# A routing chain placed between single products by tables, and six experts' weights loaded a stage early

## The chip, the cores and the metric

One Trainium2 core runs the whole program: one launch, 22,844 instructions on TensorE (matmul), VectorE, ScalarE, GpSimd and SyncE, each with its own in-order queue, tied together by semaphores that the program writes by hand. The metric is the device time of one execution in microseconds, lower is better. In the profile's rows PE is TensorE, PEld its weight loads, DVE is VectorE, ACT is ScalarE, POOL is GpSimd and SP is SyncE. A "q" behind an engine's name is its queue's own work, such as issuing a DMA.

## The reference

Four decoder layers on x of 4 batches x 512 tokens x 128 features, each a gated cross-attention to 77 context tokens and a gated feed-forward block, both on the layer-normed x. What matters here is the end of layer 2 and layer 3:

```python
# layer 2's feed-forward: 32 experts of width 64, the 6 best per token, and a shared one of width 128
out = jnp.einsum('teh,te->th', y, combine) + shared_out
# layer 3's "cross-attention": per batch, the context tokens serve as both weight matrices
h = jnp.einsum('eth,efh->etf', x, w1); g = gelu(h); out = jnp.einsum('etf,efh->eth', g, w2)
# layer 3's feed-forward: 64 experts of width 384, the 8 best per token, 160 places per expert, and a shared expert
w_topk, idx_topk = jax.lax.top_k(gates, TOPK)              # gates: softmax of x @ wg.T
rank = jnp.arange(A) - starts[se]; valid = rank < CAPACITY  # place in the expert's buffer, in token order
buf = jnp.zeros((NUM_EXPERTS, CAPACITY, H)).at[se, rank].set(x[st], mode='drop')
out = einsum(x1 * silu(x2), expert_w2)                     # of buf, per expert
combined = jnp.zeros((T, H)).at[st].add(y * weight)        # y: the token's rows of out
```

## The kernel before

Two stages are concerned; a barrier of all engines stands between stages, and x stays in on-chip memory throughout (`g.x`).

`mixture_and_last_layer` (instructions `mx_...`) computes layer 2's experts and everything of layer 3 that comes ahead of its routed experts. Its work is cut into units. A unit is 128 rows of hidden features for one batch of 512 tokens: a gate product (L637) into `ps_g`, ScalarE's silu, an up product (L639) into `ps_u`, VectorE's product of both ("part", L958), a pick product (L644) that spreads the routing weights of the unit's two experts into `ps_c`, VectorE's product with it ("hidden", L962), and a down product (L675) that adds into `sum_t` one unit later. Each mixture batch has 17 units; the first (i = 0) is the shared expert, which has no pick. After the four batches come 12 units of layer 3's shared expert, three for each batch. There is one `ps_c`, so the pick product of a unit waits until VectorE has made the hidden product of the unit before.

During batch b's units the engines also route batch b + 1 for layer 2 (`route`, VectorE: softmax, eight best, weights, a split into three bf16 parts), and carry a chain of steps for batch a = b - 1 through layer 3. The chain of batch 3 runs in the 12 last units. The steps are "back" (turn the batch's sum, add it to x, statistics; GpSimd makes the reciprocal root with a pow, L990, and the shift, L996), "turn", "hidden" and "output" (the two context products with a gelu between, add, statistics, pow), "last" (turn the normed rows), "logits", "best" and "picked" (VectorE's eight best of 64 experts), "ranks" (TensorE's prefix sums), "slots" (VectorE: place in the experts' buffers). Two dictionaries, `LOOSE` for batches 0 to 2 and `TIGHT` for batch 3, give a unit to each step; all engines share them, and each engine does its part at the end of that unit's own instructions.

When a batch's slots are there, GpSimd scatters its rows to the experts' buffers in HBM: 32 indirect DMAs (L1008), one for each of 4 tiles of 128 tokens and each of 8 choices. The rows are eight copies of a token's normed x and weights, made by ScalarE. GpSimd's queue has, for each batch a: the pow after "back", ten scatters of batch a - 1, the pow after "output", the other 22.

`run_experts` (`ex_...`) follows when all scatters have landed. Expert by expert it loads 576 KB of weights into a ring of 8, turns and multiplies up to 160 rows, and scatters the weighted results to `chosen`. At its end 16 tiles of 128 tokens are summed: each loads eight rows per token (512 KB; a ring of nine places that lies over the ring of weights), TensorE sums every second tile and VectorE the others, the result goes to one of four places of `done`, and ScalarE's queue stores it. A place of `done` is written again when its store has landed.

Of the kernel before, what the change touches and what calls it, by code (L numbers as in the profile page):

```python
# [17 lines left out]
ALU = mybir.AluOpType  # L18
# [22 lines left out]
HALF = CAP // 2  # L41
LN_EPS = 1e-5
# [385 lines left out]
def mixture_and_last_layer(nc, g, gate, ctx_gate, last_gate):  # L428
# [10 lines left out]
    with stage(nc) as ctx:  # L439
# [69 lines left out]
        SOFT_1, SOFT_2, BEST, WEIGHTS, SPLIT = 2, 3, 4, 8, 11  # L509
# [21 lines left out]
        def chain_at(k):  # L531
# [4 lines left out]
        LOOSE = {"back": 1, "turn": 3, "hidden": 4, "output": 6, "last": 9, "logits": 10, "best": 11, "picked": 13, "ranks": 15,  # L536
                 "slots": 16}
        TIGHT = {"back": 1, "turn": 2, "hidden": 3, "output": 4, "last": 5, "logits": 6, "best": 7, "picked": 8, "ranks": 9,
                 "slots": 10}

        def at(k):

            a, i = chain_at(k)
            steps = LOOSE if a < BATCH - 1 else TIGHT
            return a, [n for n, v in steps.items() if v == i and a >= 0]

        @block.tensor
        def _(pe):
# [73 lines left out]

            turn_next(0)
            route_logits(0)
            turn_weights(0)
            for k in range(UNITS + 1):
                if k < UNITS:
# [9 lines left out]
                    nc.tensor.matmul(ps_g[s][:, :], wg[:, u, :], xs, start=True, stop=True).then_inc(gate_made, 1)  # L637
                    after(pe, part_made, k - 1)
# [13 lines left out]
                    a, now = at(k)  # L652
                    if "back" in now:
                        turn_back(a, turn)
                    if "turn" in now:
                        context_turn(a)
                    if "hidden" in now:
                        context_hidden(a)
                    if "output" in now:
                        context_output(a)  # L660
                    if "last" in now:
                        last_turn(a)
                    if "logits" in now:
                        last_logits(a)
                    if "ranks" in now:
                        ranks(a)
# [14 lines left out]
        def _(act):  # L681
# [58 lines left out]

            keep_next(0)
            exponentials(0)
            keep_weights(0)
            for k in range(UNITS + 1):
                a, now = at(k)
                if k < UNITS:
                    b, i, n, u = unit(k)
# [3 lines left out]
                    if i == 0 and b >= 1:  # L751
                        keep_delta(b - 1)
# [7 lines left out]
                    if "back" in now:  # L760
                        act.wait_ge(x_added, a + 1)
                        normalised(a, cx_xn[:, :, :], cx_xn_made, 2 * a + 1)
                    if "turn" in now:
                        context_keep(a)
                    if "hidden" in now:
                        context_gelu(a)
                    if "output" in now:
                        act.wait_ge(cx_added, a + 1)
                        last_normalised(a)
                    if "last" in now:  # L770
                        last_keep(a)
                        copy_x(a, 0)
                    if "logits" in now:
                        last_exponentials(a)
                        copy_x(a, 1)
                    if "best" in now:
                        copy_x(a, 2)
                    if "picked" in now:
                        copy_x(a, 3)
                    if "ranks" in now:  # L780
                        copy_weights(a)
# [3 lines left out]
        def _(dve):  # L785
# [71 lines left out]
            def route(b, i):  # L857
                if i in (SOFT_1, SOFT_2):
                    route_softmax(b, i - SOFT_1)
                elif 0 <= i - BEST < TPB:  # L860
                    route_best(b, i - BEST)
                elif 0 <= i - WEIGHTS < 3:
                    route_weights(b, i - WEIGHTS)
                elif i == SPLIT:
                    route_split(b)
# [79 lines left out]
            normalise(0)  # L945
            for i in range(N):
                route(0, i)
            dve.wait_ge(before_made, 1)
            for k in range(UNITS):
                b, i, n, u = unit(k)  # L950
                s = k % 2
                if i == 0 and b + 1 < BATCH:
                    normalise(b + 1)
                dve.wait_ge(silu_made, k + 1)
                dve.wait_ge(up_made, k + 1)
                after(dve, summed, k - 1)
                shared = b >= BATCH or u >= PAIRS
                nc.vector.tensor_tensor((hidden if shared else part)[:, s, :], ps_u[s][:, :], act_out[:, s, :], ALU.mult).then_inc(part_made, 1)  # L958
                if not shared:
                    dve.wait_ge(part_made, k + 1)  # L960
                    dve.wait_ge(comb_made, b * PAIRS + u + 1)
                    nc.vector.tensor_tensor(hidden[:, s, :], ps_c[:, :], part[:, s, :], ALU.mult).then_inc(hidden_made, 1)  # L962
                a, now = at(k)
# [10 lines left out]
                if "slots" in now:  # L974
                    last_slots(a)
                if b > BATCH and i == 1:
# [8 lines left out]
        def _(pool):  # L985
# [26 lines left out]
            EARLY = 10  # L1012
            for a in range(BATCH):
                rstd(a, 2 * a + 1)
                if a == 0:
                    pool.wait_ge(g.zeroed, g.zero_count)
                if a >= 1:
                    scatter(a - 1, 0, EARLY)
                rstd(a, 2 * a + 2)
                if a >= 1:  # L1020
                    scatter(a - 1, EARLY, TPB * K3)
# [6 lines left out]
def run_experts(nc, g, weights, gate, out_dram):  # L1028
# [5 lines left out]
    GOT = RING * 3 * F // K3  # L1034
    TURN = ((0, 1), (2,), (3,), (4,))
    BACK = ((0,), (1,), (2,), (3, 4))
    with stage(nc) as ctx:
# [6 lines left out]
        w_flat = sb("w", [P, RING * 3 * F * P])  # L1044
        w = w_flat[:, :].rearrange("p (r c d) -> p r c d", r=RING, c=3 * F)
        got = w_flat[:, :].rearrange("p (r k d) -> p r k d", r=GOT, k=K3)
# [7 lines left out]
        done = sb("done", [P, 4, D])  # L1054
# [13 lines left out]
        block = ctx.enter_context(nc.Block())  # L1068

# [8 lines left out]
        def _(sp):  # L1078
            for e in range(E3):
# [6 lines left out]
                after(sp, t_made, e - RING + 1)  # L1086
                sp.dma_start(w[:, e % RING, :, :], weights[e, :, :, :]).then_inc(w_loaded[e % RING], 16)
# [3 lines left out]
            for t in range(TILES):  # L1091
# [6 lines left out]
                sp.dma_start(got[:, t % GOT, :, :], chosen_t[t, :, :, :]).then_inc(got_loaded[t % GOT], 16)  # L1098

        @block.tensor  # L1100
        def _(pe):
            for e in range(-1, E3 + 2):
# [10 lines left out]
                if within(e, E3):  # L1113
                    q, i = divmod(e, GROUP)
                    pe.wait_ge(w_loaded[e % RING], (e // RING + 1) * 16)
# [1097 lines left out]
```

## Time and profile before

| | us |
|---|---|
| three runs | 1507.4, 1509.57 (median), 1509.85 |
| the profiled execution | 1511.17 |
| its span, first to last instruction | 1508.9 |
| span outside | 2.3 |
| mean granted TensorE clock, share of full speed | 0.931 |

Times in rows count from the start of the span. The mixture stage begins at about 938 us, its first gate product is at 953.57, and the experts' stage begins at 1287.6. The profiler took one execution, 1.6 us above the median of the three runs.

### The profile page before, as it was taken

The numbers are of one execution on the slowest core, as the hardware profiler recorded it, in microseconds if no ns is written. First come the engines' busy times: TensorE is split into PE (matmuls) and PEld (weight loads), VectorE is DVE, ScalarE is ACT, GpSimd is POOL, SyncE is SP. The second block draws the span as 40 slices with busy tenths as digits, with TensorE's granted clock in tenths as the row PEclk, the third lists the DMA queues.
The fourth block names the chain that finished last, engine by engine and source line by source line (L and its number), as shares of the span: only waits on it lengthen the run. The fifth ranks groups of instructions, "written<-read, shape, count | busy, mean of one in ns | idle before, by whom it ended". The sixth has DMA issues, their size and how long they took to land. (4 is left out here: it accounts for less than half of the span.)

```text
span 1508.9 us, 22844 instructions
## 1 busy us (share of the span) xinstructions
PE 1301.1 (86%) x7398; PEld 898.9 (60%) x7398; DVE 910.8 (60%) x2060; ACT 710.9 (47%) x1860; POOL 648.6 (43%) x706
## 2 busy tenths in 40 slices
PE   2997999999999999589986998798988870799994
PEld 2786457557547547468843786343444330799994
DVE  5775767777776875667745675667674540244443
ACT  2564467467557547356622564235444440344440
POOL 4453653872782782621104121000356567255550
PEclk9998999999999999779986999899999995799997
DMA  6930000000000000000000000000011100777866
GB/s 231 415 134 1 0 1 2 1 1 2 1 1 2 1 1 2 1 1 1 1 1 0 1 1 1 1 1 0 27 58 53 42 27 5 263 289 282 291 225 258
DMA packets 42395, 99.03 MB, mean 66 GB/s; under 512 B 8534, under 2 KB 24634, under 8 KB 41640
## 3 DMA queue, kind: packets, MB, share of 16 engines
q1 hardware_dynamic: 31272, 83.36, 14.7%
q0 software_dynamic: 8704, 13.17, 2.6%
q8 instruction: 61, 1.00, 0.3%
q10 hardware_dynamic: 2304, 1.05, 0.2%
q14 instruction: 54, 0.44, 0.1%
HBM read 67.06 MB, written 35.23 MB: 68 GB/s over the span
## 5 line engine op out<-in xcount | busy, mean ns | idle before, releaser
L1439 PE MATMUL moh_banks<-sb_moh_wp,moh_x_t 128*128 128x512 f32 x480 | 221.2, 603 | 3.6 <-ACT moh_prod L1515 3.2
L1684 DVE TENSOR_TENSOR moh_prod<-moh_banks,moh_gated 128x1024 f32<-128x1024 f32 x96 | 117.0, 1219 | 57.0 <-PE moh_banks L1439 45.0
L1439 PEld LDWEIGHTS moh_banks<-sb_moh_wp,moh_x_t 128*128 128x128 f32 x480 | 87.1, 192 | 96.9 <-issue 83.6
L1008 POOL DMA_INDIRECT buffers<-mx_rows,mx_slot_u x128 | 125.6, 981 | 40.4 <-issue 40.4
L1201 DVE TENSOR_TENSOR ex_hid<-ex_ps,ex_sil 128x480 f32<-128x480 f32 x64 | 42.1, 658 | 137.0 <-PE ex_ps L1120 114.0
L1120 PE MATMUL ex_ps<-ex_x_t,ex_w 128*128 128x160 f32 x768 | 117.2, 303 | 0.5 <-DMA ex_w<-in_l_experts 0.5
L1515 ACT ACTIVATE moh_prod<-moh_banks,moh_gated 128x64 f32<-128x64 f32 x384 | 83.9, 329 | 67.1 <-PE moh_banks L1439 41.6
L1674 DVE TENSOR_REDUCE moh_ntop<-moh_banks 128x1 f32<-128x512 f32 x120 | 77.2, 685 | 62.8 <-PE moh_banks L1377 62.5
L1732 POOL TENSOR_TENSOR moh_half<-moh_spread 128x640 f32<-128x640 f32 x32 | 50.3, 1582 | 142.6 <-DVE moh_spread L1666 142.6
L1120 PEld LDWEIGHTS ex_ps<-ex_x_t,ex_w 128*128 128x128 f32 x768 | 108.4, 193 | 1.0 <-DMA ex_w<-in_l_experts 0.9
L1524 ACT ACTIVATE moh_probs<-moh_banks,moh_ntop 128x512 f32<-128x512 f32 x120 | 81.7, 687 | 47.5 <-DVE moh_ntop L1674 47.5
L1233 POOL DMA_INDIRECT chosen<-ex_out,ex_rows x80 | 79.1, 988 | 31.5 <-POOL ex_pad_p L1231 18.4
L958 DVE TENSOR_TENSOR mx_part<-mx_ps_u,mx_act_out 128x512 f32<-128x512 f32 x64 | 44.2, 690 | 75.6 <-PE mx_ps_u L639 39.2
L750 ACT ACTIVATE mx_act_out<-mx_ps_g 128x512 f32<-128x512 f32 x80 | 47.2, 594 | 85.6 <-PE mx_ps_g L637 85.4
L1754 POOL TENSOR_TENSOR moh_total<-moh_total,moh_prod 128x512 f32<-128x512 f32 x64 | 84.2, 1316 | 7.1
L990 POOL TENSOR_TENSOR norm<-norm,consts 128x4 f32<-128x4 f32 x8 | 8.2, 1030 | 166.6 <-DVE norm L878 148.1
L1390 PE MATMUL moh_banks<-consts,moh_probs 128*128 128x128 f32 x512 | 70.1, 279 | 2.5 <-DVE moh_prod L1684 1.6
L637 PE MATMUL mx_ps_g<-mx_x_t,sb_moe_wg 128*128 128x512 f32 x136 | 71.3, 606 | 0.0
L1377 PE MATMUL moh_banks<-moh_k_t,moh_q_t 64*128 64x256 f32 x480 | 68.9, 401 | 2.1 <-ACT moh_probs L1524 2.1
L1543 ACT COPY moh_p_t<-moh_banks 128x512 f32<-128x512 f32 x128 | 68.8, 597 | 4.1 <-PE moh_banks L1390 4.1
L639 PE MATMUL mx_ps_u<-mx_x_t,sb_moe_wu 128*128 128x512 f32 x136 | 70.7, 602 | 0.0
L675 PE MATMUL mx_sum_t<-mx_hidden,sb_moe_wd 128*128 128x512 f32 x136 | 70.6, 600 | 0.0
(394 smaller groups left out, 3026.4 us busy)
## 6 DMA issues: line engine op xcount, KB each, us to landing
ex_w<-in_l_experts SPq DMA_DIRECT2D x64, 576.0 KB, 6.9
chosen<-zero_rows SPq DMA_DIRECT2D x16, 512.0 KB, 14.8
ex_w<-chosen SPq DMA_DIRECT2D x16, 512.0 KB, 7.5
buffers<-no_tokens SPq DMA_DIRECT2D x10, 772.0 KB, 23.6
ex_rows<-buffers SPq DMA_DIRECT2D x16, 482.5 KB, 4.0
sb_moh_wp<-in_moh_wp SPq DMA_DIRECT2D x1, 3840.0 KB, 18.5
buffers<-mx_rows,mx_slot_u POOLq DMA_INDIRECT x128, 2.4
chosen<-ex_out,ex_rows POOLq DMA_INDIRECT x80, 4.7
```

The lines of the kernel that those rows point to most:

```text
L637: nc.tensor.matmul(ps_g[s][:, :], wg[:, u, :], xs, start=True, stop=True).then_inc(gate_made, 1)
L639: nc.tensor.matmul(ps_u[s][:, :], wu[:, u, :], xs, start=True, stop=True).then_inc(up_made, 1)
L675: nc.tensor.matmul(sum_t[:, :], w["moe_wd" if b < BATCH else "l3_wd"][:, u, :], hidden[:, (k - 1) % 2, :], start=i == 0, stop=i == n - 1). ...
L1008: nc.gpsimd.indirect_dma_start(g.buffers[:, :], bass.IndirectOffsetOnAxis(ap=slot_u[:, s, j, k:k + 1], axis=0), rows[:, s, j, k, :], None, ...
L1120: last = nc.tensor.matmul(bank[s][:, c, :], w[:, e % RING, first + c, :], x_t[:, q % 2, i * CAP:(i + 1) * CAP], start=True, stop=True)
L1233: nc.gpsimd.indirect_dma_start(g.chosen[:, :], bass.IndirectOffsetOnAxis(ap=rows[:, q % RG, n, D:D + 1].bitcast(U32), axis=0), out[:, n, : ...
L1439: nc.tensor.matmul(banks[:, e, :], x_t[:, b % 2, j, :], w["moh_wp"][:, kind * ME + e, :], start=True, stop=True).then_inc(projected, 1)
L1515: last = nc.scalar.mul(prod[:, m % 2, 0, h * MD:(h + 1) * MD], banks[:, 0, h * MD:(h + 1) * MD], gated[:, j, 1 if kind == 0 else 0, h, 0:1])
L1524: nc.scalar.activation(probs[:, u % 4, :], score_bank(u)[:, :], ACT.Exp, bias=ntop[:, u % 4:u % 4 + 1], accum_out=sums[:, q, h:h + 1]).the ...
L1674: nc.vector.tensor_reduce(ntop[:, u % 4:u % 4 + 1], score_bank(u)[:, :], AX.X, ALU.max, negate=True).then_inc(topped, 1)
L1684: nc.vector.tensor_tensor(prod[:, s, e:e + width, :].rearrange("p e (h d) -> p e h d", h=MH), banks[:, e:e + width, :].rearrange("p e (h d ...
L1754: nc.gpsimd.tensor_tensor(dst, dst, prod[:, s, e, :], ALU.add).then_inc(summed, 1)
```

## The change

The chain's steps get one table per engine (`PE_AT`, `ACT_AT`, `DVE_AT`, and `..._AT_END` for batch 3). An entry names a unit and a place in it: after the gate, up or down product on TensorE; ahead of a unit's own instructions ("first") or behind them ("after") on the others. "Slots" of batches 0 to 2 comes in unit 13, not 16; of batch 3 ahead of unit 9's product, not behind unit 10's. GpSimd scatters choice by choice instead of tile by tile; the first four scatters read rows that need no copies, so the wait for copies comes behind them. Its queue now has 12 scatters of batch a - 1 ahead of the pow after "back", 8 between the two pows, 12 behind. VectorE's routing of the next batch is spread differently (`BEST`, `WEIGHTS`, `SPLIT`). SyncE loads the weights of experts 0 to 5 at the start of the mixture stage, into the space of a weight of layer 0 (`moh_wp`) that is not read any more; places 0 to 5 of the ring lie there from then on. The final sums are written into `g.x` itself, and the wait for a store goes.

```diff
+        PE_AT = {"back": (1, "gate"), "turn": (3, "down"), "hidden": (4, "up"), "output": (5, "up"), "last": (8, "up"),
+                 "logits": (9, "gate"), "ranks": (13, "gate")}
+        PE_AT_END = {"back": (1, "gate"), "turn": (3, "up"), "hidden": (3, "down"), "output": (4, "up"), "last": (6, "up"),
+                     "logits": (6, "down"), "ranks": (9, "gate")}
+        ACT_AT = {"back": (2, "after"), "turn": (3, "after"), "hidden": (4, "after"), "output": (7, "after"), "last": (8, "after"),
+                  "copy 0": (9, "after"), "logits": (10, "after"), "copy 1": (10, "after"), "copy 2": (11, "after"),
+                  "copy 3": (12, "after"), "weights": (13, "after")}
+        ACT_AT_END = {"back": (2, "after"), "turn": (3, "after"), "hidden": (4, "first"), "output": (6, "after"), "last": (6, "after"),
+                      "logits": (7, "first"), "copy 0": (8, "after"), "copy 1": (8, "after"), "copy 2": (9, "after"),
+                      "copy 3": (9, "after"), "weights": (9, "after")}
+        DVE_AT = {"back": (1, "after"), "output": (5, "after"), "logits": (9, "after"), "best": (10, "after"), "picked": (11, "after"),
+                  "slots": (13, "after")}
+        DVE_AT_END = {"back": (1, "first"), "output": (4, "first"), "logits": (7, "first"), "best": (8, "first"),
+                      "picked": (8, "first"), "slots": (9, "first")}
...
-        SOFT_1, SOFT_2, BEST, WEIGHTS, SPLIT = 2, 3, 4, 8, 11
+        SOFT_1, SOFT_2, BEST, WEIGHTS, SPLIT = 2, 3, (4, 6), (7, 8, 12), 14
...
+        block.sync(g.load_experts)
...
                     nc.tensor.matmul(ps_g[s][:, :], wg[:, u, :], xs, start=True, stop=True).then_inc(gate_made, 1)
+                    chain_step(k, "gate")
...
+                    chain_step(k, "up")
...
+                if k < UNITS:
+                    chain_step(k, "down")
...
-                    pool.wait_ge(copied, (a + 1) * 2 * TPB)
...
-                    j, k = divmod(n, K3)
+                    k, j = divmod(n, TPB)
+                    if n == TPB:
+                        pool.wait_ge(copied, (a + 1) * 2 * TPB)
...
+            FIRST, SECOND = 12, 20
             for a in range(BATCH):
+                if a == 1:
+                    pool.wait_ge(g.zeroed, g.zero_count)
+                if a:
+                    scatter(a - 1, 0, FIRST)
                 rstd(a, 2 * a + 1)
...
+                if a:
+                    scatter(a - 1, FIRST, SECOND)
                 rstd(a, 2 * a + 2)
...
+                if a:
+                    scatter(a - 1, SECOND, TPB * K3)
...
-                after(sp, t_made, e - RING + 1)
-                sp.dma_start(w[:, e % RING, :, :], weights[e, :, :, :]).then_inc(w_loaded[e % RING], 16)
+                if e >= EARLY:
+                    after(sp, t_made, e - RING + 1)
+                    sp.dma_start(w(e), weights[e, :, :, :]).then_inc(w_loaded[e % RING], 16)
...
-                    after(act, out_stored[t % 4], t // 4 * 16)
-                    nc.scalar.copy(done[:, t % 4, :], ps_1[n % 2][:, 0, 0:D]).then_inc(sum_kept, 1)
+                    nc.scalar.copy(g.x[:, t, :], ps_1[n % 2][:, 0, 0:D]).then_inc(sum_kept, 1)
...
-                after(dve, out_stored[t % 4], t // 4 * 16)
-                nc.vector.tensor_tensor(done[:, t % 4, :], got[:, r, 0, :], g.x[:, t, :], ALU.add).then_inc(added, 1)
+                nc.vector.tensor_tensor(g.x[:, t, :], got(t)[:, 0, :], g.x[:, t, :], ALU.add).then_inc(added, 1)
...
+    def load_experts(sp):
+        for e in range(EARLY):
+            sp.dma_start(g.w_early[:, e, :, :], arrays["l3_experts"][e, :, :, :]).then_inc(g.w_early_loaded[e], 16)
```

## Rows read from the trace of the kernel before

**Rows 1.** Windows: busy us of each engine (instructions), TensorE's clock, DMA share, GB/s.

```profile
1237.00:1288.00 51.00, 3.62 (x10) 1.27 (x8) 4.67 (x17) 1.03 (x2) 35.03 (x38) 0.56 0.04 8
```

**Rows 2.** Timeline of GpSimd: start us, us, instruction, idle before and its releaser.

```profile
1193.36 1.04 POOL L990 TENSOR_TENSOR norm<-norm,consts 128x4 f32<-128x4 f32 x1 [11.23 <-DVE norm L878]
...
1195.37 1.04 POOL L1008 DMA_INDIRECT buffers<-mx_rows,mx_slot_u  x1 [0.54 <-issue]
...
1241.87 1.00 POOL L1008 DMA_INDIRECT buffers<-mx_rows,mx_slot_u  x1 [0.16 <-issue]
...
1281.51 0.97 POOL L1008 DMA_INDIRECT buffers<-mx_rows,mx_slot_u  x1 [0.30 <-issue]
```

**Rows 3.** Timeline of VectorE, mixture stage.

```profile
1176.90 0.09 DVE L919 MATCH_VALUE_LOAD mx_l_left<-mx_l_best,mx_l_soft 128x8 f32 x1
...
1180.01 0.68 DVE L958 TENSOR_TENSOR mx_part<-mx_ps_u,mx_act_out 128x512 f32<-128x512 f32 x1
...
1186.36 0.21 DVE L933 TENSOR_TENSOR mx_before<-mx_before,mx_taken 128x64 bf16<-128x64 bf16 x1
...
1189.60 0.18 DVE L942 CAST mx_slot_u<-mx_slot 128x32 uint32<-128x32 f32 x1
...
1191.00 0.74 DVE L884 SCALAR_TENSOR_TENSOR x<-mx_turn,tanh,x 128x512 f32<-128x512 f32 x1
...
1193.19 0.16 DVE L880 TENSOR_SCALAR mx_minus_mean<-mx_mv 128x4 f32<-128x4 f32 x1
...
1239.82 0.38 DVE L942 CAST mx_slot_u<-mx_slot 128x32 uint32<-128x32 f32 x1
```

**Rows 4.** TensorE's waits, mixture stage: us in total, times, longest.

```profile
PE mx_ps_c L644 <- DVE mx_hidden L962: 19.5, 14, 2.8
```

**Rows 5.** Timeline of ScalarE, mixture stage.

```profile
1141.69 1.28 ACT L721 ACT_TABLE_LOAD   x1
...
1194.77 1.65 ACT L706 ACTIVATE mx_cx_xn<-x,mx_shift,norm 128x128 f32<-128x128 f32 x4 [4.69 <-POOL mx_shift L996]
```

**Rows 6.** Windows of the last sums, columns as in rows 1.

```profile
1494.00:1498.00 4.00, 3.10 (x25) 2.97 (x26) 1.62 (x5) 0.28 (x2) 0.00 (x0) 1.00 1.04 411
1498.00:1502.00 4.00, 1.39 (x13) 1.20 (x11) 2.85 (x7) 0.40 (x2) 0.00 (x0) 1.00 0.65 228
```

**Rows 7.** Timeline of VectorE, the last sums.

```profile
1492.33 0.29 DVE L1222 TENSOR_TENSOR ex_done<-ex_w,x 128x128 f32<-128x128 f32 x1 [4.32 <-DMA out<-ex_done]
...
1504.36 1.14 DVE L1217 TENSOR_TENSOR ex_w<-ex_w 128x512 f32<-128x512 f32 x2
...
1505.86 0.29 DVE L1222 TENSOR_TENSOR ex_done<-ex_w,x 128x128 f32<-128x128 f32 x1
```

**Rows 8.** Timeline of TensorE, mixture stage; a float32 product shows as two matmuls (x2).

```profile
1005.77 1.02 PE L637 MATMUL mx_ps_g<-mx_x_t,sb_moe_wg 128*128 128x512 f32 x2
...
1143.67 1.02 PE L637 MATMUL mx_ps_g<-mx_x_t,sb_moe_wg 128*128 128x512 f32 x2
...
1146.46 1.02 PE L637 MATMUL mx_ps_g<-mx_x_t,sb_moe_wg 128*128 128x512 f32 x2
...
1158.53 1.91 PE L637 MATMUL mx_ps_g<-mx_x_t,sb_moe_wg 128*128 128x512 f32 x2
...
1188.42 1.02 PE L637 MATMUL mx_ps_g<-mx_l_xt,sb_l_wx 128*128 128x512 f32 x2
...
1196.47 1.12 PE L585 MATMUL mx_turn<-consts,mx_cx_xn 128*128 128x128 f32 x4 [3.15 <-ACT mx_cx_xn L706]
...
1202.45 1.02 PE L590 MATMUL mx_turn<-mx_cx_t,sb_ctx_t 128*77 128x512 f32 x2
```

**Rows 9.** The page's slices: DMA's busy share in tenths, 40 slices of the span.

```profile
DMA  6930000000000000000000000000011100777866
```

**Rows 10.** Timeline of TensorE, the experts' first products.

```profile
1293.28 3.57 PE L1120 MATMUL ex_ps<-ex_x_t,ex_w 128*128 128x160 f32 x12 [0.51 <-DMA ex_w<-in_l_experts]
```

**Rows 11.** The page's groups: all scatters of the mixture stage, busy, mean ns, idle before.

```profile
L1008 POOL DMA_INDIRECT buffers<-mx_rows,mx_slot_u x128 | 125.6, 981 | 40.4 <-issue 40.4
```

More of the change, by code:

```diff
@@ L41 @@
 HALF = CAP // 2
+EARLY = 6
 LN_EPS = 1e-5
@@ L534, in chain_at, with due @@
             return a, k - (a + 1) * N
[L536 to L541, printed above, removed]
+        PE_AT = {"back": (1, "gate"), "turn": (3, "down"), "hidden": (4, "up"), "output": (5, "up"), "last": (8, "up"),
[12 more added lines that the diff above has]
+                      "picked": (8, "first"), "slots": (9, "first")}
+        def due(k, place, table, table_at_end):
             a, i = chain_at(k)
-            steps = LOOSE if a < BATCH - 1 else TIGHT
-            return a, [n for n, v in steps.items() if v == i and a >= 0]
+            steps = table if a < BATCH - 1 else table_at_end
+            return a, [n for n, v in steps.items() if v == (i, place) and a >= 0]
+        block.sync(g.load_experts)
         @block.tensor
@@ L621, in ranks, with chain_step @@
                 last.then_inc(ranked, 1)
+            def chain_step(k, place):
+                a, now = due(k, place, PE_AT, PE_AT_END)
+                if "back" in now:
+                    turn_back(a, turn)
+                if "turn" in now:
+                    context_turn(a)
+                if "hidden" in now:
+                    context_hidden(a)
+                if "output" in now:
+                    context_output(a)
+                if "last" in now:
+                    last_turn(a)
+                if "logits" in now:
+                    last_logits(a)
+                if "ranks" in now:
+                    ranks(a)
             turn_next(0)
@@ L651, in _ @@
                             turn_weights(b + 1)
[L652 to L666, printed above, removed]
+                    chain_step(k, "up")
                     if b > BATCH and i == 1:
@@ L739, in copy_weights, with chain_step @@
                     nc.scalar.copy(rows[:, a % 2, j, 1:, D + 1:], rows[:, a % 2, j, 0:1, D + 1:].to_broadcast([P, K3 - 1, E3])).then_inc(copied, 1)
+            def chain_step(k, place):
+                a, now = due(k, place, ACT_AT, ACT_AT_END)
+                if "back" in now:
+                    act.wait_ge(x_added, a + 1)
+                    normalised(a, cx_xn[:, :, :], cx_xn_made, 2 * a + 1)
+                if "turn" in now:
+                    context_keep(a)
+                if "hidden" in now:
+                    context_gelu(a)
+                if "output" in now:
+                    act.wait_ge(cx_added, a + 1)
+                    last_normalised(a)
+                if "last" in now:
+                    last_keep(a)
+                if "logits" in now:
+                    last_exponentials(a)
+                for j in range(TPB):
+                    if f"copy {j}" in now:
+                        copy_x(a, j)
+                if "weights" in now:
+                    copy_weights(a)
             keep_next(0)
@@ L743, in _ @@
             keep_weights(0)
-            for k in range(UNITS + 1):
-                a, now = at(k)
+            for k in range(UNITS):
                 if k < UNITS:
+                    chain_step(k, "first")
                     b, i, n, u = unit(k)
@@ L759, in _ @@
                             keep_weights(b + 1)
[L760 to L781, printed above, removed]
+                    chain_step(k, "after")
+                    if i == 0 and b > BATCH:
+                        keep_delta(b - 1)
             keep_delta(2 * BATCH - 1)
@@ L943, in last_slots, with chain_step @@
                 assert l_done[0] == (a + 1) * L_CHAIN
[L945 to L963, printed above, removed]
+            def chain_step(k, place):
+                a, now = due(k, place, DVE_AT, DVE_AT_END)
                 if "back" in now:
```

74 lines of the change are left out of this document (49 added, 25 removed).

## The prediction

> **What bounds the kernel now.** I read the stages first. From 1237 to 1288 us TensorE is busy for 3.62 of 51 us and GpSimd for 35.03 [rows 1]: the experts' stage waits for GpSimd to issue scatters. GpSimd's own timeline comes next [rows 2]: the 32 scatters of the last batch (batch 3) start at 1241.87 and the last starts at 1281.51, so one takes (1281.51 - 1241.87) / 31 = 1.279 us, and nothing stands between them. Two things let them start, and they are nearly tied. The slot numbers of batch 3 are written at 1239.82 + 0.38 = 1240.20 [rows 3], and GpSimd was still issuing the scatters of batch 2 until just before 1241.87 (its idle time there is 0.16) [rows 2]. So a gain needs both earlier: GpSimd's previous scatters and the chain of steps that makes the slots. Batch 2's slots were made at 1189.60 + 0.18 = 1189.78 [rows 3], yet its first scatter went out at 1195.37, since the pow of batch 3's statistics stands ahead of it in GpSimd's queue, and that waited until 1193.36 for VectorE [rows 2].
>
> The pace of the units before that is TensorE's. Its waits in this stage [rows 4] name one culprit: the pick product waits for VectorE's `hidden`, 19.5 us in 14 waits. The reason is order within queues. In unit 1 ScalarE stops at the step "back", ahead of the next silu, until VectorE's add and statistics (1191.00 to 1193.35, 2.35 us [rows 3]) and GpSimd's pow and shift (1193.36 to 1194.77, 1.41 us [rows 2, 5]) are through. The silu is late, so `hidden` is, so the pick is.
>
> In the last stage I read the transfer rate: 411 GB/s up to 1498, then 228 [rows 6], while VectorE stands 4.32 us for a store of an earlier tile [rows 7].
>
> **The three batches that carry a chain.** A unit is 2.79 us (1143.67 to 1146.46 [rows 8]): three equal products and a pick of a quarter, so 0.86, 0.86, 0.22, 0.86. I walk the new queues from the gate product of unit 1 at 0, and write down only where the pick is late.
>
> - First chain batch (it also routes the next one). The turn now stands after the gate, so VectorE's add starts when `hidden` of unit 1 is done, at 3.75 (gate 0.86, four transposes about half of that, up 0.86 and a quarter of a microsecond until it can be read, two products 1.4), and ends at 6.1; pow and shift to 7.5. ScalarE has done silu 2 by then, but the routing's exponentials with their table load (1.28 [rows 5]) keep it until 8.45; four normalisations (1.65 [rows 5]) to 10.1; a table load, silu 3 and VectorE's two products (0.68 each [rows 3]) to 13.45. The pick of unit 4 is due at 12.4: 1.1 late. In unit 10 an exponential between two table loads makes it 0.4 at unit 12. "Picked" takes 1180.01 - 1176.90 = 3.11 us of VectorE [rows 3] in unit 11: 1.1 late at unit 13. "Slots" takes 1189.78 - 1186.36 = 3.42 us [rows 3]; in unit 16 it was followed by the shared unit, which has no pick; in unit 13 it is not, and the pick of unit 15 is 1.5 late. Sum 4.1. The slots are made at 49.6, the batch lasts 57.7.
> - Second. The scatters now stand ahead of the pow: first one 0.84 after the slots (slots, then the small add, then the start-up seen before 1195.37), 12 x 1.279 = 15.35, so the pow starts at 49.6 + 0.84 + 15.35 - 57.7 = 8.1, not 6.1. That is 2.0 us of new wait on GpSimd, and 1.15 more on TensorE: 5.25.
> - Third (no routing). The pow is again at 8.1, the context turn waits 2.5; then 0.4, 1.1 and 0.4: 4.4.
>
> Sum 13.8 in place of 19.5: 5.7. After one of the old waits the clock was granted at its lower level (1.91 us for a gate of two matmuls, 1158.53, against 1.02 [rows 8]); two such products cost 1.7, which I take as gone. **7.4** saved of the 182.65 us from 1005.77 to 1188.42 [rows 8]. Bounds: 0 if VectorE's bursts cost as much as the old waits, 14 if half of mine are hidden.
>
> **The tail.** G is the gate of unit 1 of the last layer, 1188.42 before. Then, from G to the end of the last scatter, it took 1281.51 + 0.97 - 1188.42 = 94.1. Now: batch 2's slots at G - 7.75, 0.84 and 15.35 for twelve scatters, so the pow starts at G + 8.45 although VectorE has its input at G + 3.85, and the context turn at G + 8.45 + 1.41 + 1.65 + 0.1 = G + 11.6. Before it was at 1196.47, G + 8.05 [rows 8]: this step becomes 3.5 us later. TensorE waits 4.3 us there (3.15 before), so I keep the lower clock behind it, as from 1196.47 to 1202.45 [rows 8]. From there to the slots it took 1240.20 - 1196.47 = 43.7. The compact tables walk so, from the turn at 0, each instruction as long as its kind is in the old tail: turn, copy and hidden product 4.5; table load and gelu 5.35; output product 7.95; add and statistics 10.3; pow 11.75 (GpSimd has ended its eight scatters at 9.05); ScalarE after silu 6 at 13.5, normalisations 15.15; turn and copy 16.45; logits 17.6; subtract and exponential 19.0; table load, silu 7 and its product 21.65; add of a finished batch 0.74 and best 1.05, then picked 26.45; a product 27.1; slots 30.4. So the slots are at G + 42.0, the first scatter 0.84 later, and 31 x 1.279 + 0.97 = 40.6 end at G + 83.5. **10.6** saved. The remaining twelve scatters of batch 2 end at G + 39, so GpSimd is free in time. Bounds: 13.6 with the clock at its upper level throughout, 7 if one more of these steps catches a unit's wait.
>
> Copies of x and weights: ScalarE's seven-row copies end before the slots in both tables, and the first four scatters read row 0, which needs none; nothing.
>
> **Early weights.** Six loads go out at the stage's start, on a queue with nothing behind them there, and in slices where the DMA is empty [rows 9]; nothing. They take the place of the first experts' loads, but the first product there waited only 0.51 for a weight, the rest for its rows [rows 10]: **0.5**; 0 to 1.5 (if the rows land sooner with less behind them).
>
> **Sums in place.** The nine-deep ring of loads is as deep as before. 228 x 4 = 912 KB moved after 1498, at 411 at most 2.2 us, so the loads end at 1499.9, at the latest 1500.2 [rows 6]. VectorE, no longer held by stores (4.32 [rows 7]), then has only the last tile to do, 1.79 (1504.36 to 1506.15), and ends its last add at about 1502 instead of 1506.15 [rows 7]; the store behind it is the same. **4.0**; 2 to 4.5.
>
> **Sum.** 7.4 + 10.6 + 0.5 + 4.0 = 22.5. The profiled execution took 1511.2 (span 1508.9, 2.3 around it), so 1488.7; the median of the runs is 1.6 below that execution, so 1487.1. I say 1487.
>
> **A rule against it.** Scatters now run beside units that they did not run beside. All 128 of them had 125.6 busy and 40.4 idle, 1.297 us each [rows 11], most of them beside a working VectorE, so I see no price. The Trainium skill (SBUF — State Buffer, Who interferes with whom) says that VectorE instructions with two inputs in SBUF, or in a two-port mode, and GpSimd's reads or descriptor writes shut each other out for a whole instruction. By that rule the scatters would stretch, which is the last rival below; so far the trace does not bear it out.
>
> **Rivals.**
> - *VectorE's bursts eat the middle* (0.2). Picked in 11, slots in 13 and split in 14 come within four units whose picks all wait for `hidden`. For it: the first two bursts are each longer than a unit's spare 1.4 us (2.79 less two products). Against it: three late picks of at most 1.5 are already counted. Without the 7.4: 1494.5.
> - *The waits vanish* (0.2). The pow is not late by the twelve scatters since the units run slower than I walk, the clock stays up in the tail, half the middle waits go: 3.0 + 6.9 more, 1477.
> - *The end is bound by the transfers* (0.07). If stores that start earlier only push the loads back, the 4.0 is 1 and the time 1490.
> - *Scatters stretch beside VectorE* (0.02), the other side. Place: the twelve ahead of the pow. If each waits for one 0.68 instruction, the pow is 8.2 us later in two batches and in the tail, 24.6 in all: 1511.7. It decides from 0.62 us for each scatter; the mean of all 128 is 0.02 above that of the tail's 32.
>
> **Chances.** Forecast 0.5, rivals 0.2, 0.2, 0.07, 0.02; 0.01 left. The first two rivals with their bounds set the range: 1477 to 1498. A change under 0.2%, 3 us, is what this kernel's measurement can't tell from none; it needs the whole middle and most of the tail to fail: faster 0.95, same 0.03, slower 0.02.
>
> **What would show it.** TensorE's waits for `hidden` at about 14 us in place of 19.5; GpSimd's pow standing directly behind the twelfth scatter in two batches and in the tail, and a TensorE wait of about 4 us at the context turn; batch 3's first scatter at about 1224 behind an idle GpSimd, the last ending near 1264; no wait for a store in the last stage and the last add within 3 us of the last load. I am wrong if the pow comes before the twelfth scatter ends, or if picks wait more than now.

## The result, and the profile after

The changed kernel took 1485.45 us (median of 4 runs, 1484.57 to 1486.17) against 1509.71 (4 runs, 1507.4 to 1510.74): ratio 0.9841, 95% interval [0.9824, 0.9858]. 1487 was forecast. Its profiled execution took 1486.17 us with a span of 1484.1, 24.8 less than before.

I cut both traces at the same events: the first product of the stage, the gate product of unit 1 of the first batch that carries a chain, the same of the last layer (G), the end of the last scatter, the first product of the experts, the end of the last add.

| us | before | after | difference | forecast |
|---|---|---|---|---|
| start of the stage | 953.57 | 952.53 | -1.0 | 0 |
| first batch | 52.2 | 53.4 | +1.2 | 0 |
| middle, three batches | 182.65 | 172.30 | -10.35 | -7.4 |
| tail, G to the last scatter's end | 94.06 | 81.93 | -12.1 | -10.6 |
| last scatter to first expert product | 10.80 | 10.79 | 0.0 | -0.5 |
| experts and sums | 212.87 | 210.40 | -2.5 | -4.0 |

The forecast time is 1.6 us above the measured one, but its terms are not as near: the middle and the tail gave 4.5 us more than forecast, the weights and the sums 2.0 less, and the stretches together gave 24.8 where 22.5 was forecast. That the time came out so near is in part luck, as misses of both signs offset each other. The start of the stage lay between 950.42 and 955.26 in all 14 profiles of this study, so its -1.0 is spread.

TensorE's waits from 960 to 1270 us (total, times, longest), against [rows 4]:

```profile
PE mx_ps_c L675 <- DVE mx_hidden L1001: 8.3, 11, 1.3
PE mx_turn L598 <- ACT mx_cx_xn L725: 6.7, 3, 3.7
```

The pick waits 8.3 us for `hidden` instead of 19.5. The second line is the price: the context turn waits 1.0, 2.0 and 3.7 us in the three batches whose pow stands behind scatters. Before, it waited only in the tail, 3.15 us [rows 8].

GpSimd's timeline, against [rows 2]:

```profile
1170.48 0.19 POOL L1031 TENSOR_TENSOR mx_pad_p<-mx_pad_p 128x1 f32<-128x1 f32 x1 [10.49 <-issue]
1171.19 1.00 POOL L1036 DMA_INDIRECT buffers<-mx_rows,mx_slot_u  x1 [0.52 <-issue]
...
1185.28 0.97 POOL L1036 DMA_INDIRECT buffers<-mx_rows,mx_slot_u  x1 [0.30 <-issue]
1186.25 1.07 POOL L1017 TENSOR_TENSOR norm<-norm,consts 128x4 f32<-128x4 f32 x1
...
1214.42 1.07 POOL L1036 DMA_INDIRECT buffers<-mx_rows,mx_slot_u  x1 [0.30 <-issue]
1218.81 0.19 POOL L1031 TENSOR_TENSOR mx_pad_p<-mx_pad_p 128x1 f32<-128x1 f32 x1 [3.32 <-issue]
1219.52 1.00 POOL L1036 DMA_INDIRECT buffers<-mx_rows,mx_slot_u  x1 [0.53 <-issue]
...
1259.16 0.97 POOL L1036 DMA_INDIRECT buffers<-mx_rows,mx_slot_u  x1 [0.30 <-issue]
```

Batch 2's scatters start at 1171.19, 7 us ahead of G (1178.20) instead of 7 us behind it. The pow at 1186.25 has no idle time in front: it stands directly behind the twelfth scatter, 4 us after VectorE had its input ready. 3.32 us of idle time then lie ahead of the last batch: here GpSimd waits for the slots, and no longer the slots for GpSimd.

TensorE around that pow and at the experts' start, against [rows 8] and [rows 10]:

```profile
1178.20 1.02 PE L667 MATMUL mx_ps_g<-mx_l_xt,sb_l_wx 128*128 128x512 f32 x2
...
1189.39 0.66 PE L598 MATMUL mx_turn<-consts,mx_cx_xn 128*128 128x128 f32 x4 [3.69 <-ACT mx_cx_xn L725]
1191.42 1.91 PE L603 MATMUL mx_turn<-mx_cx_t,sb_ctx_t 128*77 128x512 f32 x2
...
1269.68 0.90 PE L1150 MATMUL ex_ps_x<-consts,ex_rows 128*128 128x128 f32 x3 [44.14 <-DMA ex_rows<-buffers]
1270.92 3.54 PE L1162 MATMUL ex_ps<-ex_x_t,sb_moh_wp 128*128 128x160 f32 x12 [0.34 <-ACT ex_x_t L1197]
```

Behind the 3.69 us wait a product takes 1.91 us instead of 1.02, the lower of the two levels of the clock. At the experts' start the wait for a weight is gone, but the product is no earlier: it stands behind the rows.

The end: windows (columns as in [rows 6]), and VectorE, against [rows 7]:

```profile
1472.00:1476.00 4.00, 3.41 (x31) 3.22 (x30) 2.23 (x5) 0.27 (x1) 0.00 (x0) 1.00 1.05 407
1476.00:1480.00 4.00, 0.34 (x4) 0.15 (x2) 3.25 (x9) 0.27 (x1) 0.00 (x0) 1.00 0.68 231
```
```profile
1477.80 1.15 DVE L1258 TENSOR_TENSOR sb_moh_wp<-sb_moh_wp 128x512 f32<-128x512 f32 x2 [0.54 <-DMA sb_moh_wp<-chosen]
...
1479.53 1.14 DVE L1258 TENSOR_TENSOR sb_moh_wp<-sb_moh_wp 128x512 f32<-128x512 f32 x2
...
1481.03 0.29 DVE L1262 TENSOR_TENSOR x<-sb_moh_wp,x 128x128 f32<-128x128 f32 x1
```

No wait for a store is left; at 1477.80 VectorE waits for a load, that of tile 14, and does tile 15 right behind it. By the trace the load of tile 14 landed at 1477.78 and that of tile 15 at 1479.18, so VectorE takes up tile 15 only 0.35 us after its load: the loads set nearly all of the end.

### The profile page after: what moved, and what is told of

Read it like the earlier page. It is cut to its first block and busy times, and to the rows that moved or that the text cites. A ratio compares the mean times of both kernels' runs of the same rounds, so it can differ in the third digit from the quotient of the medians.

```text
span 1484.1 us, 22824 instructions
## 1 busy us (share of the span) xinstructions
PE 1296.3 (87%) x7398; PEld 896.5 (60%) x7398; DVE 910.9 (61%) x2060; ACT 711.0 (48%) x1860; POOL 649.3 (44%) x706
## 5 line engine op out<-in xcount | busy, mean ns | idle before, releaser
L1162 PE MATMUL ex_ps<-ex_x_t,sb_moh_wp 128*128 128x160 f32 x576 | 88.4, 304 | 0.3 <-ACT ex_x_t L1197 0.3
L1162 PEld LDWEIGHTS ex_ps<-ex_x_t,sb_moh_wp 128*128 128x128 f32 x576 | 81.7, 194 | 0.7 <-issue 0.7
L1430 PEld LDWEIGHTS moh_banks<-consts,moh_probs 128*128 128x128 f32 x512 | 54.8, 140 | 25.8 <-issue 21.6
```

Source lines behind the costliest of these rows:

```text
L1162: last = nc.tensor.matmul(bank[s][:, c, :], w(e)[:, first + c, :], x_t[:, q % 2, i * CAP:(i + 1) * CAP], start=True, stop=True)
L1430: last = nc.tensor.transpose(turn_p[i % 2][:, c, :], probs[:, i % 4, c * P:(c + 1) * P], g.ident)
```

## The experiments

Each kernel is the changed one with the edit shown, timed in 5 rounds; ratios are to the kernel before. The stage times come from each one's profile, cut as in the table above.

**Sums through `done` again.** The four separate tiles come back, with their waits for the stores.

```diff
-                nc.vector.tensor_tensor(g.x[:, t, :], got(t)[:, 0, :], g.x[:, t, :], ALU.add)
+                after(dve, out_stored[t % 4], t // 4 * 16)
+                nc.vector.tensor_tensor(done[:, t % 4, :], got(t)[:, 0, :], g.x[:, t, :], ALU.add)
```

> The changed kernel, but with its end sums again written to four separate tiles, each held until its store of four tiles ago has landed; all else as changed. Theory from the trace after: the sums in place gave 2.4 us (from the first load to the last add 29.9 us before, 27.55 us after), so this kernel takes 1485.45 + 2.4 = about 1487.9 us, and its end shows VectorE's waits for stores again. Prediction's own term: 4.0 us, so 1489.5. Rival: the transfers bound the end either way, 0 to 1 us, 1485.5 to 1486.5.

Measured: 1489.1 us, ratio 0.9868 [0.9853, 0.9883]. Experts and sums take 213.24 us (210.40 with the sums in place), middle and tail are unchanged to 0.02 us. VectorE's waits:

```profile
DVE ex_done L1265 <- DMA out<-ex_done: 7.7, 4, 3.9
```

So the sums in place are worth 2.8 us by the traces, 3.6 by the medians, whose intervals overlap a little: between the theory and the prediction's 4.0. The rival (0 to 1) falls by the trace, as this stretch is 209.8 to 210.6 us in nine profiles with the sums in place and the same split of tiles.

**No early weights.** The six loads move back into the experts' stage (`EARLY = 0`, the ring of loads for the sums still nine deep).

> The changed kernel, but with all experts' weights loaded when the expert stage begins, none during the mixed stage. Theory: the first expert product waits for its rows, not for its weights (10.79 us behind the last scatter, against 10.80 before), so the early loads give nothing there: 0.0 us, 1485.5. Prediction's own term: 0.5 us, so 1486.0 with a wait of about 0.5 us for weights at the first expert product. Rival: the six early loads disturb the first batch of the mixed stage (three products at the lower clock at 952.5 to 958.7, about 1.2 us more than before): without them that batch gives 1.2 us back, 1484.3.

Measured: 1485.88 us, 0.9848 [0.9834, 0.9863]. From the last scatter to the first expert product 10.74 us (10.79 with them):

```profile
1270.52 3.57 PE L1162 MATMUL ex_ps<-ex_x_t,ex_w 128*128 128x160 f32 x12 [0.52 <-DMA ex_w<-in_l_experts]
```

The 0.52 us wait for a weight is back and costs nothing, as other waits cover that time. The first batch takes 53.25 us without the loads, so they did not lengthen it: the rival falls.

**Ten scatters ahead of the pow.**

```diff
-            FIRST, SECOND = 12, 20
+            FIRST, SECOND = 10, 18
```

> The changed kernel, but with 10 scatters instead of 12 ahead of a batch's first pow, and 8 again between the two pows. Theory: the pow has its inputs at 1069.5, 1128.4 and 1182.1 and runs behind the 12th scatter at 1071.62, 1130.13 and 1186.25, so it is 2.1, 1.8 and 4.2 us late; two scatters fewer bring it forward by 2.1, 1.8 and 2.56 us. TensorE's waits at the context turn fall from 1.0, 2.0 and 3.7 us to 0, 0.2 and 1.1, and the last batch's scatters start 2.6 us earlier within the tail, as GpSimd stands idle for 3.3 us ahead of them. Sum: 1.0 + 1.8 + 2.6 = 5.4 us faster than the changed kernel, about 1480. Rival: what TensorE doesn't wait at the context turn it waits later, for VectorE's product of the next units, and GpSimd's own chain of 32 scatters sets the tail: 0 to 1 us, 1484.5 to 1485.5.

Measured: 1477.93 us, 0.9790 [0.9776, 0.9804], faster than the changed kernel (0.9841 [0.9824, 0.9858]). Middle 169.06 us (-3.2), tail 78.04 (-3.9). The theory's mechanism held, and the tail gave more than its 2.6, as the context turn's wait fell from 3.7 to 1.1 us and no product ran at the lower clock behind it. GpSimd now has no gap at the tail's first scatter:

```profile
1181.18 1.05 POOL L1017 TENSOR_TENSOR norm<-norm,consts 128x4 f32<-128x4 f32 x1
1193.01 1.05 POOL L1017 TENSOR_TENSOR norm<-norm,consts 128x4 f32<-128x4 f32 x1
1212.55 0.23 POOL L1031 TENSOR_TENSOR mx_pad_p<-mx_pad_p 128x1 f32<-128x1 f32 x1
```

**Eight scatters ahead** (`FIRST, SECOND = 8, 16`).

> The changed kernel with 8 scatters ahead of the first pow and 8 between the two. Theory: with 10 the pows of the middle already wait for their inputs (0.46 and 0.82 us), so the middle stays at 169 us; in the tail the pow would run 1.6 us earlier than with 10, but GpSimd then stands idle for about 1 us ahead of it, and as its 32 scatters and two pows fill the time up to the tail's first scatter, that idle time is added: 0.5 to 1 us slower than with 10, 1478.5 to 1479. Rival: the routing chain sets the tail with 10 still: 1.6 us faster, 1476.3.

Measured: 1479.3 us, 0.9798 [0.9785, 0.9812]. By the time alone it can't be told from ten. In the trace the middle is the same (169.12 us) and the tail 0.9 longer (78.93), with 0.95 us of idle time ahead of the pow, as the theory has it: the pow at G + 3.9 waits for its input from VectorE, not for scatters any more, and GpSimd's queue sets the tail.

**None ahead: GpSimd's order of before** (the pow, 10 scatters, the second pow, 22).

> The changed kernel, but with GpSimd's order of before: a batch's first pow, 10 scatters of the batch ahead, its second pow, the other 22. Theory: the pow then runs as soon as its inputs are there, so TensorE's waits at the context turn (1.0, 2.0 and 3.7 us) go, but slots that are ready 7 us ahead of the tail's gate wait for the pow, and the 32 scatters of batch 2 start 13 us later in the tail and end 49 us behind its gate, not 37: the last batch's scatters start some 8 us later. Sum: -3.0 in the middle, +8 in the tail, about 1490.5 us. Rival: the chain of routing steps sets the tail, not GpSimd's 64 scatters: all three waits go and nothing comes in their place, 1485.45 - 6.7 = 1478.8.

Measured: 1488.01 us, 0.9861 [0.9847, 0.9876]. Middle 169.41 us (-2.9), tail 89.14 (+7.2): both halves of the theory. The two traces so differ by 4.3 us; the medians differ by 2.6, with intervals that overlap. Batch 2's scatters begin only behind the tail's pow, and the last batch stands right behind them, at 1221.83 with G at 1173.69:

```profile
1177.60 1.04 POOL L1017 TENSOR_TENSOR norm<-norm,consts 128x4 f32<-128x4 f32 x1 [8.15 <-DVE norm L901]
...
1221.83 0.23 POOL L1031 TENSOR_TENSOR mx_pad_p<-mx_pad_p 128x1 f32<-128x1 f32 x1
```

**Slots in unit 16.**

```diff
-                  "slots": (13, "after")}
+                  "slots": (16, "after")}
```

> The changed kernel with one step of the middle batches back where it was: VectorE's slots in unit 16, not 13. Everything else as changed, the 12 scatters ahead of the pow too. Theory: the pow stands behind 12 scatters that can't start before the slots, so three units of 2.9 us push it back by 8.6 us in each of three batches, and TensorE waits so much longer at the context turn: 3 x 8.6 = 26 us slower, about 1511, as slow as the kernel before. Rival: units 13 to 16 hold slack: at most 3 us, 1485.5 to 1488.5.

Measured: 1514.3 us, 1.0035 [1.0022, 1.0049]: slower than the kernel before. Middle 191.4 us (+19.1), tail 91.04 (+9.1). TensorE waits at the context turn 10.2, 11.1 and 12.7 us, each 9 more:

```profile
PE mx_turn L598 <- ACT mx_cx_xn L725: 34.0, 3, 12.7
```

With the slots in unit 16 the scatters ahead of the pow cost more than the whole change gains; none ahead with late slots was not run.

**The tail's steps at the ends of units again**, slots in unit 10 (the tables for the last batch as the kernel before had them).

> The changed kernel, but with the last batch's routing steps (the tail) where they were before: at the ends of units, slots in unit 10. Middle batches and GpSimd's order as changed. Theory: the context turn still waits for the pow behind 12 scatters, and each later step comes up to one unit later; with the slots one unit of 3 us later the tail is 3 to 6 us longer, 1488.5 to 1491.5. Rival: the tail's 12.2 us came from GpSimd's order alone, the table of the last batch gives nothing: 1485.5.

Measured: 1493.71 us, 0.9896 [0.9881, 0.9910]. The tail is 90.41 us (+8.5), more than expected: from the pow to the tail's small add 41.0 us (1189.37 to 1230.39), 32.6 in the changed kernel (1186.25 to 1218.81). TensorE's waits from 1176 to 1240:

```profile
PE mx_turn L602 <- ACT mx_cx_xn L729: 6.3, 1, 6.3
PE mx_turn L620 <- ACT mx_rows L729: 3.0, 1, 3.0
```

The rival (GpSimd's order alone) falls: two thirds of the tail's gain needs the compact table.

**The middle's steps at the ends of their units.** Slots and most other steps stay in the units of the changed table, but not all: ScalarE's "back" goes from unit 2 to 1, and, outside the lines shown, "output" goes from unit 5 to 6 on TensorE and VectorE and from 7 to 6 on ScalarE, whose "logits" and copies come a unit earlier. So places and units change together.

```diff
-        ACT_AT = {"back": (2, "after"), "turn": (3, "after"), ...
+        ACT_AT = {"back": (1, "after"), "turn": (3, "after"), ...
-        PE_AT = {"back": (1, "gate"), "turn": (3, "down"), ...
+        PE_AT = {"back": (1, "up"), "turn": (3, "up"), ...
```

> The changed kernel, but the routing steps of the middle three batches at the ends of their units on every engine, as before, though in the units of the changed table (slots in unit 13). Theory: the wait of TensorE for the product behind a burst of VectorE depends on the place between the single products; the 8 us that the middle gained in waits come back in most part: about 1492. Rival: it is the units that count, by which bursts of routing of the next batch and of the last layer come apart on VectorE: at most 2 us, 1485.5 to 1487.5.

Measured: 1506.58 us, 0.9978 [0.9970, 0.9987]. Middle 194.0 us (+21.7): both expectations were far too low, and as units moved too, the run can't tell place from unit. One wait for `hidden`, in the second batch with a chain:

```profile
1077.46 1.05 POOL L1021 TENSOR_TENSOR norm<-norm,consts 128x4 f32<-128x4 f32 x1
1078.90 1.65 ACT L729 ACTIVATE mx_cx_xn<-x,mx_shift,norm 128x128 f32<-128x128 f32 x4 [6.50 <-POOL mx_shift L1027]
1080.45 0.57 ACT L795 ACTIVATE mx_act_out<-mx_ps_g 128x512 f32<-128x512 f32 x1
1081.06 0.69 DVE L1001 TENSOR_TENSOR mx_part<-mx_ps_u,mx_act_out 128x512 f32<-128x512 f32 x1 [6.17 <-ACT mx_act_out L795]
...
1082.53 0.61 PE L679 MATMUL mx_ps_c<-mx_comb_t,pick 96*128 96x512 bf16 x1 [4.06 <-DVE mx_hidden L1005]
...
1083.78 1.92 PE L696 MATMUL mx_sum_t<-mx_hidden,sb_moe_wd 128*128 128x512 f32 x2
```

ScalarE stands 6.50 us at the normalisation, for the pow behind twelve scatters, with unit 2's silu queued behind it; VectorE and TensorE follow, and the next products run at the lower clock. In all, the waits for `hidden` and at the context turn grew by 14.1 us (8.3 + 3.0 to 25.4); products at the lower clock are most of the rest, some 6 us by their lengths.

**The same, with ScalarE's "back" in unit 2.**

```diff
-        ACT_AT = {"back": (1, "after"), "turn": (3, "after"), ...
+        ACT_AT = {"back": (2, "after"), "turn": (3, "after"), ...
```

> The kernel with the middle batches' steps at the ends of their units (21 us slower than the changed kernel, its middle 192.5 us against 172.3), with one step moved: ScalarE's normalising for the context, which waits for the pow, stands in unit 2, as in the changed table, not in unit 1. Theory: in unit 1 it holds back ScalarE's activation of unit 2 until 12 scatters and the pow are through, and TensorE then waits 4.1 and 5.1 us for the product; in unit 2 it holds back unit 3's, by when the pow is nearly there. Both waits fall to 1 to 2 us and some 2 us of lower clock behind them go: 6 to 10 us of the 21 come back, 1497 to 1501. Rival: the bursts of VectorE at the ends of units make the waits; this step gives at most 2 us, 1504.5 to 1506.5.

Measured: 1500.42 us, 0.9939 [0.9926, 0.9953]: 6.2 us come back, the theory's lower end. Middle 187.1 us; waits for `hidden` 14.2. So this one step is a third of the loss, and 14.8 us still hang on the other moves. The trace names the largest: in each of the three batches the pick of unit 8 waits 2.4 us, 7.2 in all, and the changed kernel has no wait there. ScalarE stands at "output", now in unit 6, for the second pow and its shift, with the silu of unit 7 behind it:

```profile
1091.42 1.65 ACT L729 ACTIVATE mx_rows<-x,mx_shift,norm 128x128 f32<-128x128 f32 x4 [5.42 <-POOL mx_shift L1027]
...
1095.11 0.39 PE L679 MATMUL mx_ps_c<-mx_comb_t,pick 96*128 96x512 bf16 x1 [2.41 <-DVE mx_hidden L1005]
...
1095.96 1.92 PE L696 MATMUL mx_sum_t<-mx_hidden,sb_moe_wd 128*128 128x512 f32 x2
```

So "output" is held up as "back" was; moving it alone was not tried.

**Tile 14 on TensorE**, so that VectorE has one tile after the last loads.

```diff
-        on_pe = [t for t in range(TILES) if t % 2 == 0 and t < TILES - 2]
+        on_pe = [t for t in range(TILES) if t % 2 == 0]
```

> The changed kernel, but with tile 14 of the end sums on TensorE, so that VectorE has one tile after the last loads, not two. Theory: VectorE's tiles 14 and 15 run one behind the other from 1477.80 to 1481.32; with tile 15 alone the last add ends at about 1479.6, TensorE's tile 14 (2.4 us of products and 0.3 us of copy) at about 1480.5, so 0.8 us faster, about 1484.7, which only the trace can show. Rival: the last stores, issued by ScalarE one behind the other, set the end: 0.

Measured: 1485.95 us, 0.9838 [0.9823, 0.9852]; experts and sums 210.0 us. Nine profiles without this edit lie between 209.8 and 210.6, so it gives nothing that can be told. VectorE's last tile:

```profile
1479.89 1.15 DVE L1258 TENSOR_TENSOR sb_moh_wp<-sb_moh_wp 128x512 f32<-128x512 f32 x2 [2.38 <-DMA sb_moh_wp<-chosen]
```

With nothing else to do, VectorE waits 2.38 us for the load of tile 15, which lands 25.6 us after the first of these loads was issued (1454.29). In the changed kernel they begin at 1453.77 and it lands 25.4 us later, at 1479.18, just ahead of 1479.53, where VectorE takes it up. The theory falls: but for these 0.35 us the transfers set the end, not VectorE's two tiles, and the rival named the wrong transfer, a store.

**Ten scatters and tile 14.**

> The changed kernel with 10 scatters ahead of the pow, 8 between the pows, and tile 14 on TensorE. Theory: the two add, 1477.93 - 0.4 = about 1477.5. Rival: the tile gives nothing, 1477.9; a run can hardly tell these apart, the trace can by the time from the first expert product to the last add (210.0 against 210.5 us).

Measured: 1479.11 us, 0.9800 [0.9786, 0.9813], experts and sums 209.83 us: the tile adds nothing to the ten scatters.

**Slots in unit 12, eleven scatters (19 ahead of the second pow), tile 14.** The third step of the next batch's routing weights moves from unit 12 to 13 with it.

```diff
-                 "logits": (9, "gate"), "ranks": (13, "gate")}
+                 "logits": (9, "gate"), "ranks": (12, "down")}
-                  "slots": (13, "after")}
+                  "slots": (12, "after")}
```

> The kernel with 10 scatters ahead of the pow and with tile 14 on TensorE, and beyond these the middle batches' ranks behind the last product of unit 12 and their slots in unit 12 (the third weights step of the batch ahead moves to unit 13), with 11 scatters ahead of the first pow. Theory: with 10 scatters ahead GpSimd's 32 scatters and two pows stand without a gap from slots to the tail's first scatter, so each microsecond by which batch 2's slots come earlier is one of the tail; VectorE reaches them 1.3 us earlier. Sum: 1.3 + 0.4 us faster than the kernel with 10, about 1476. Rival: the longer burst of VectorE in unit 12 makes TensorE wait 1.3 us more in each of three batches, which eats the gain: 1478 to 1480.

Measured: 1479.18 us, 0.9804 [0.9792, 0.9817], no faster than ten scatters alone. Both sides were right in kind: the tail is 1.4 us shorter (76.61) than with ten, the middle 2.3 longer (171.32) where the rival had 3.9.

The lowest median is that of the edit of one line, ten scatters ahead of the pow, 18 ahead of the second; the three other kernels with 8 to 11 ahead can't be told from it by time. Two parts of the change were not taken back by themselves: VectorE's new spread of the next batch's routing, and scattering choice by choice.

## Why the prediction was right, and where it was not

- **The bound.** Right. GpSimd's previous scatters and the routing chain were nearly tied, and both had to come earlier. With the old order of GpSimd the tail loses 7.2 us, with the old table of the last batch 8.5; neither alone would have given the 12.1.
- **The middle, 7.4 forecast, 10.35 measured.** Mis-sized. The order of events is the one walked: the pow behind the twelfth scatter, and 2.0 us of wait at the context turn in the third batch (2.5 forecast). But the late picks and turns are 3.3, 4.55 and 3.44 us, 11.3 in all, where the walk had 13.8: each wait was 0.1 to 0.5 us shorter than walked. The waits fell by 8.2 us (19.5 to 11.3); the other 2.2 fit the lower clock, forecast at 1.7, at which no product of the middle runs now: before, five matmuls of the middle ran in whole or in part at it, behind the wait at 1157.19, and took 1.9 us longer for it.
- **The steps "back" and "output".** The prediction saw that ScalarE stops at "back" ahead of a silu, and took it as an old wait that goes. It named no price for leaving it in place. With the twelve scatters ahead of the pow it is 6.2 us. It also gave "back" as the one reason of the 19.5 us, and there it was incomplete: the picks of units 3 and 4, behind "back", waited 7.8 us of them, and those of unit 8 another 7.4, in three waits like this one:

```profile
1036.39 0.39 PE L644 MATMUL mx_ps_c<-mx_comb_t,pick 96*128 96x512 bf16 x1 [2.55 <-DVE mx_hidden L962]
```

  These stood behind "output", where ScalarE waited for the second pow in unit 6 with a silu behind it. The walk has no wait there and does not say why; in the changed table VectorE does its part in unit 5 and ScalarE in unit 7, and the waits are gone.
- **The tail, 10.6 forecast, 12.1 measured.** Right in each step up to the turn: the pow at G + 8.05 (8.45), the turn at G + 11.2 (11.6), a wait of 3.7 us (4.3), lower clock behind it. From the turn to the slots it took 1.1 us less than walked (29.3 against 30.4).
- **Early weights, 0.5 forecast, 0.0 measured.** The step that failed is that a wait seen at the first expert product is worth its length. The product stands behind the rows: without the early loads the wait of 0.52 us is there and the product no later.
- **Sums in place, 4.0 forecast, 2.5 to 3.6 measured.** VectorE's waits for stores went, and the last add ends 2.1 us behind the last load (1.8 forecast). The step that failed is when the loads end: forecast at most 24.0 us after the first was issued (1476.22 to 1500.2), where the trace of before has 24.2 and that of after 25.4. With stores held back again, in the first experiment, it is 24.4, so the sums in place themselves lengthen the loads by about 1 us. That earlier stores take transfers from the loads fits this, but is not shown. The rival "bound by the transfers" was right in kind; it had 1 us left of the 4.0, where 2.5 or more are.
- **The rule against it.** The page's group of all 128 scatters:

```profile
L1036 POOL DMA_INDIRECT buffers<-mx_rows,mx_slot_u x128 | 126.3, 986 | 41.3 <-issue 41.3
```

  That is 1.309 us each, against 1.297 [rows 11], and the twelve ahead of the tail's pow come 1.281 us apart, so the rival falls. But the prediction and its rival used the rule too widely. The Trainium skill (SBUF — State Buffer, Who interferes with whom) says that a VectorE instruction with two inputs in SBUF, the on-chip memory, contends with a GpSimd instruction that reads SBUF. The units' products of 0.68 us, by which the rival priced it, take one input from the banks that TensorE writes (`mx_ps_u`, `mx_ps_c`). One scatter of the 128 does start during a long instruction with two inputs in SBUF, and takes 1.67 us:

```profile
1090.36 1.67 POOL L1036 DMA_INDIRECT buffers<-mx_rows,mx_slot_u  x1 [0.30 <-issue]
```
```profile
1090.22 0.96 DVE L856 TENSOR_TENSOR mx_hit<-consts,mx_best_f 128x768 f32<-128x768 f32 x1
```

  The trace agrees with the rule there: in all 13 profiles of the changed kernel and the experiments one scatter meets this instruction, and it takes 1.67 to 1.69 us where it starts 0.12 to 0.14 us behind it, 1.23 and 1.26 where it starts 0.58 and 0.56 behind it, so it ends later the more of the instruction is left. The price here is 0.7 us of GpSimd's time, once.
- **The first batch** took 1.2 us more, which no step had foreseen, and which is not the change's doing (below).

## What to carry over

Work on an in-order queue can be moved ahead of a step that others wait for, if the queue has idle time there and the work's input comes early enough: with the slots in unit 13, scatters ahead of the pow gained 2.6 us (twelve) to 10.1 us (ten) over none by the medians, 4.3 to 11.4 by the middle and tail of the traces; twelve of them with the slots in unit 16 are 28.9 us slower than with the slots in unit 13. How much to move is a number to work out, not a yes or no: none, 8, 10 and 12 scatters gave tails of 89.1, 78.9, 78.0 and 81.9 us, and the best is where the step's input and the queue come free together. When a step in a queue is made to wait longer, look at what stands behind it on every engine that waits: one normalisation a unit too early cost 6.2 us.

## What the runs showed of the hardware

- The first batch of the stage took 52.1 to 52.2 us in the four profiles where its first gate product stood at 953.57 us or later, and 53.2 to 53.4 in the ten where it stood at 953.34 or earlier, whatever the kernel. In the long ones the batch's second gate product, its third product in all, still runs at the lower clock (1.8 to 1.9 us); in the short ones it takes 1.02. So a microsecond here goes with when the stage starts, and not with an edit. Why the border lies there stays open.
- The same wait does not always leave the lower clock behind it. In the changed kernel, a wait of 1.99 us at the context turn of the third batch is followed by products of 1.02 us; with the old tail tables, whose code is the same up to there, the same wait was followed by this:

```profile
1134.67 0.66 PE L602 MATMUL mx_turn<-consts,mx_cx_xn 128*128 128x128 f32 x4 [1.99 <-ACT mx_cx_xn L729]
1135.16 1.41 PE L671 MATMUL mx_ps_g<-mx_x_t,sb_moe_wg 128*128 128x512 f32 x2
1136.37 1.91 PE L674 MATMUL mx_ps_u<-mx_x_t,sb_moe_wu 128*128 128x512 f32 x2
```

  That cost 1.7 us of its middle (173.99 against 172.30).
